# Transformer layer with ternary feed-forward weights: transposes on TensorE, projections one head ahead, row sums in column groups

## The edit

- y1, q1 and q2 are transposed by TensorE with an identity matrix into PSUM, eight blocks of 128 x 128 at a time, and copied out by ScalarE (for y1 by VectorE and ScalarE). The DMA transposes are gone. The banks for the output projection and the feed-forward matmuls are six instead of eight.
- K and Q are projected one head ahead: two buffers of each instead of three; the first stage projects head 0 only, and head 14 has fills for head 15.
- The norms are made in units 8 to 11 and 14 to 17 of a head, with square, matmul and reduction in three successive units.
- The row sums are made every second unit. For queries from 512 on, key tile kt uses columns 32*(kt%4) on of the array (ones of 32 columns, PSUM partitions from 32*(kt%4)). VectorE splits the partial sums into two bf16 parts, and two matmuls add them up (`total_sums`).
- Output weights are loaded in quarters, one after each store of an attention output; `tq` has four buffers instead of two; `wq_n` is fp8.

```diff
 def fill_halves(hd, i):
-    if hd >= 14:
+    if hd >= 15:
         return []
 # sync: load of x no longer interleaved with dma_start_transpose of y1t, q1st, qt (all removed)
 # sync, vector
-                        in_=tq[u % 2][:]).then_inc(qz_spilled[u % 2], 16)
+                        in_=tq[u % 4][:]).then_inc(qz_spilled[u % 4], 16)
 # gpsimd
-        wv_load(0)
         wkq_load(0)
+        wv_load(0)
+        e.wait_ge(ln1_stats, 10)
         wkq_load(1)
-        wkq_load(2)
-                e.dma_start(out=wo[0][:], in_=wol[0]).then_inc(wo_ld[0], 16)
-                e.dma_start(out=wo[1][:], in_=wol[1]).then_inc(wo_ld[1], 16)
-            if hd == 14: ... wo[2], wo[3], bo_b, xr_load(0), xr_load(1)
                 o_store(4 * hd + qb)
+                if 12 <= hd < 15:
+                    wo_load(hd - 12, qb)      # a quarter, 128 x 2048
 # vector
+        def split_sums(hq):                   # at the first unit of the next query block
+            e.wait_ge(pv_mm, hd * NU + UNITS.index((qb, 2 * qb + 1)) + 1)
+            e.tensor_copy(out=s_hi[0:n, :], in_=sum_bank(hq)[0:n, :])
+            e.drain()
+            e.tensor_tensor(out=s_lo[0:n, :], in0=sum_bank(hq)[0:n, :], in1=s_hi[0:n, :],
+                            op=ALU.subtract).then_inc(sum_split, 1)
 # scalar
+        def tr_out(job, dst, half, t):
+            e.wait_ge(tr_mm, job + 1)
+            e.activation(out=dst...[:, 8 * half:8 * half + 8, t * 128:(t + 1) * 128],
+                         in_=TRB[6 + job % 2], func=ACT.Identity, bias=0.0, scale=1.0).then_inc(tr_evac, 1)
 # tensor, attention
-            for kt, q0, n, off in unit_parts(qb, p):
-                e.matmul(sum_bank(hq)[:, q0:q0 + n], ones_bf[:], p_t[g % 3][:, off:off + n],
-                         start=(kt == 0), stop=(kt == 2 * ns - 1))
+            if p % 2 == 1:
+                for u, pp in ((g - 1, p - 1), (g, p)):
+                    for kt, q0, n, off in unit_parts(qb, pp):
+                        grp = 0 if qb == 0 else 32 * (kt % 4)
+                        first = kt == 0 if qb == 0 else kt < 4
+                        last = kt == 2 * ns - 1 if qb == 0 else kt >= 2 * ns - 4
+                        e.matmul(sum_bank(hq)[grp:grp + 32, q0:q0 + n], ones_bf[:, 0:32],
+                                 p_t[u % 3][:, off:off + n], start=first, stop=last)
+        def total_sums(hq):                   # after the first unit of the next query block
+            n = 32 if hq % 4 == 0 else 128
+            e.wait_ge(sum_split, hq + 1)
+            e.matmul(sum_bank(hq), ones_bf[0:n, :], s_hi[0:n, :], start=True, stop=False)
+            e.matmul(sum_bank(hq), ones_bf[0:n, :], s_lo[0:n, :], start=False, stop=True).then_inc(sum_mm, 1)
-            h = hd + 2
+            h = hd + 1
-                if i >= 12 and hd < 14:
+                if hd + 1 < H and i in NORM_AT:      # (8, 9, 10, 11, 14, 15, 16, 17)
 # tensor, transposes
+        def transpose_8(job, src, k):
+            if job >= 2:
+                e.wait_ge(tr_evac, job - 1)
+            for c in range(8):
+                mm = e.transpose(out=TRB[6 + job % 2][:, c, :], in_=src[:, (8 * k + c) * 128:(8 * k + c + 1) * 128],
+                                 identity=ident[:])
+            mm.then_inc(tr_mm, 1)
 # up-projection
+                if j >= 6 and t >= 2:
+                    q2_transposes(4 * b + t - 2, j - 6)
 # down-projection
+                        if r == 0 and c == 16 and t < 2:
+                            q2_transposes(4 * b + 2 + t, 0)
                     mm.then_inc(dn_mm, 1)
+                    if r == 0 and t < 2:
+                        q2_transposes(4 * b + 2 + t, 1)
+                    if b < 3 and (r, t) in Q1_PUT:   # ((0, 3), (1, 1), (1, 3), (2, 1))
+                        q1_transposes(4 * (b + 1) + Q1_PUT.index((r, t)))
```

More of the change, by code:

```diff
@@ L37 @@
 ST_SLOTS = 5 * NU
-QZ_FROM = 5 * NU + 14
+TOT_AT = 5 * NU + 4
+QZ_FROM = TOT_AT + 2
 QZ_SLOTS = 14 * NU - QZ_FROM
@@ L42 @@
 Q1_AT = (6, 8, 10, 12)
+Q1_PUT = ((0, 3), (1, 1), (1, 3), (2, 1))
+NORM_AT = (8, 9, 10, 11, 14, 15, 16, 17)
 def unit_parts(qb, p):
@@ L157, in build_core @@
     vg = [at("vg0", 81920, NT * 512, BF16), at("vg1", 98304, NT * 512, BF16)]
[L158 to L161, removed]
+    kh = [at(f"kh{i}", 114688 + 4096 * i, S, BF16) for i in range(2)]
+    qh = [at(f"qh{i}", 122880 + 4096 * i, S, BF16) for i in range(2)]
+    wk = [at(f"wk{i}", 131072 + 4096 * i, DC * 128, BF16) for i in range(2)]
+    wq = [at(f"wq{i}", 139264 + 4096 * i, DC * 128, BF16) for i in range(2)]
     p_t = [at(f"pt{i}", 163840 + 2048 * i, 1024, BF16) for i in range(3)]
@@ L167, in build_core @@
     wbuf = [at(f"wbuf{i}", 184320 + 4096 * i, WU) for i in range(4)]
-    wq_n = at("wq_n", 200704, WU, BF16)
+    wq_n = at("wq_n", 200704, WU, F8)
+    s_hi = at("s_hi", 201728, 512, BF16)
+    s_lo = at("s_lo", 206848, 512, BF16)
     tq = [at(f"tq{i}", 202752 + 1024 * i, WU, F8) for i in range(4)]
     xt = [at("xt0", 98304, D), at("xt1", 106496, D), at("xt2", 184320, D), at("xt3", 192512, D)]
-    y1t = [at("y1t0", 122880, D, BF16), at("y1t1", 135168, D, BF16)]
+    y1t = [at(f"y1t{i}", 147456 + 4096 * i, D, BF16) for i in range(4)]
     tri_f = at("tri_f", 163840, 256)
     wo = [at("wo0", 65536, DC * 512, BF16), at("wo1", 81920, DC * 512, BF16),
-          at("wo2", 0, DC * 512, BF16), at("wo3", 16384, DC * 512, BF16)]
+          at("wo2", 147456, DC * 512, BF16), at("wo3", 0, DC * 512, BF16)]
     ob = [at(f"ob{i}", 32768 + 16384 * i, H * 512, BF16) for i in range(2)]
@@ L179, in build_core @@
     x2t = [at(f"x2t{i}", 131072 + 4096 * i, D, BF16) for i in range(2)]
-    xr = [at(f"xr{i}", 139264 + 8192 * i, D) for i in range(2)]
-    bo_b = at("bo_b", 155648, D)
+    xr = [at(f"xr{i}", 16384 + 8192 * i, D) for i in range(2)]
+    bo_b = at("bo_b", 139264, D)
     x2in = [at(f"x2in{i}", 98304 + 4096 * i, D, BF16) for i in range(2)]
@@ L193, in build_core @@
           [at("qt2", 73728, D, BF16), at("qt3", 77824, D, BF16)]]
+    with nc.psum_tensor("psT", [128, 8192], BF16) as tr_handle:
+        PST = tr_handle
+    TRB = [PST[:, i * 1024:(i + 1) * 1024].rearrange("p (c f) -> p c f", f=128) for i in range(8)]
     PSA = es.enter_context(nc.psum_tensor("psA", [128, 2048], F32))
@@ L214, in build_core @@
     ln1_applied = sem("ln1_applied")
-    y1_tr = [sem(f"y1_tr{i}") for i in range(2)]
+    y1_mm = sem("y1_mm")
+    y1_lo = sem("y1_lo")
+    y1_hi = sem("y1_hi")
     wv_ld = [sem(f"wv_ld{i}") for i in range(4)]
-    wk_ld = [sem(f"wk_ld{i}") for i in range(3)]
-    wq_ld = [sem(f"wq_ld{i}") for i in range(3)]
+    wk_ld = [sem(f"wk_ld{i}") for i in range(2)]
+    wq_ld = [sem(f"wq_ld{i}") for i in range(2)]
     bv_ld = sem("bv_ld")
@@ L233, in build_core @@
     pv_mm = sem("pv_mm")
+    sum_split = sem("sum_split")
+    sum_mm = sem("sum_mm")
     sum_read = sem("sum_read")
@@ L243, in build_core @@
     qz_done = sem("qz_done")
-    qz_spilled = [sem(f"qz_spilled{i}") for i in range(2)]
+    qz_spilled = [sem(f"qz_spilled{i}") for i in range(4)]
     wo_ld = [sem(f"wo_ld{i}") for i in range(4)]
@@ L262, in build_core @@
     q1_done = sem("q1_done")
-    q1_tr = sem("q1_tr")
+    tr_mm = sem("tr_mm")
+    tr_evac = sem("tr_evac")
     up_mm = sem("up_mm")
@@ L267, in build_core @@
     q2_done = [sem(f"q2_done{i}") for i in range(2)]
-    q2_tr = [[sem(f"q2_tr{i}{k}") for k in range(2)] for i in range(2)]
     dn_mm = sem("dn_mm")
@@ L282, in masks_before, with norm_index, ffn_bank, q1_job @@
         return 2 * (4 * hd + qb) + (p - 2 * qb)
-    def norm_index(hd, n):
-        return 16 + 8 * hd + n
+    def norm_index(h, n):
+        return 8 * h + n
+    def ffn_bank(gu):
+        return BANK[(4 * NT + gu) % 6]
+    def q1_job(n, k):
+        return 2 * n + k if n < 4 else 24 * (n // 4) + 2 * (n % 4) + k
+    def q2_job(n, hf, k):
+        return 8 + 24 * (n // 4) + 4 * (n % 4) + 2 * hf + k
+    def y1_block(t, half):
+        return y1_fm[:].rearrange("p (c s) -> p c s", s=S)[:, 8 * half:8 * half + 8, t * 128:(t + 1) * 128]
     def sync_prog(e):
-        for i in range(4):
-            e.dma_start(out=xt[i][:], in_=x_in[i * 128:(i + 1) * 128, :]).then_inc(x_ld[i], 16)
         for i in range(NT):
[L293 to L299, removed]
+            if i >= 4:
+                e.wait_ge(ln1_applied, i - 3)
+            e.dma_start(out=xt[i % 4][:], in_=x_in[i * 128:(i + 1) * 128, :]).then_inc(x_ld[i % 4], 16)
+        e.wait_ge(ln1_applied, NT)
         def unit_load(u, ring):
@@ L345, in sync_prog @@
             if i in Q1_AT:
-                n = Q1_AT.index(i)
-                q1_transpose(n)
-                x2in_load(n + 2)
+                x2in_load(Q1_AT.index(i) + 2)
         for b in range(4):
[L351 to L359, removed]
             for t in range(4):
@@ L393, in wkq_load, with wo_load @@
         def wkq_load(h):
[L394 to L399, removed]
+            if h >= 2:
+                e.wait_ge(k_mm, kq_index(h - 2, 3) + 1)
```

(221 more changed lines are left out.)

146 lines of the change are left out of this document (72 added, 74 removed).

## The computation

```python
# per sequence: S = 2048, D = 2048, 16 heads of 128, feed-forward width 4096
y = layernorm(x)
Q, K, V = (y@Wq.T + bq)*c, (y@Wk.T + bk)*c, y@Wv.T + bv     # c = 128 ** -0.25
P = softmax(where(causal, Q@K.T, -inf))                      # per head
x = x + layernorm(concat_heads(P@V) @ Wo.T + bo)
h = layernorm(x)
h = act_quant(h) @ weight_quant(w_up).T                      # 8 bits per row; weights -1, 0, 1 times mean|w|
h = square(relu(h))
x = x + layernorm(act_quant(h) @ weight_quant(w_down).T)
```

## Baseline

| | before |
|---|---|
| time, median of 3 | 2415.54 us (2413.65 to 2420.53) |
| the profiled execution's own time | 2421.56 us |
| its span, slowest core (5) | 2419.9 us |
| PE busy | 2205.2 us, 91% |
| VectorE (DVE) busy | 1296.2 us, 54% |
| ScalarE (ACT) busy | 673.5 us, 28% |
| granted TensorE clock, eight cores | 0.984 to 0.990 |
| moved by DMA | 381.58 MB, 158 GB/s |

### Its profile

How to read it: one execution, slowest core, us unless ns; L and a number is a source line. 1 busy time by engine, 2 the same in 40 slices (tenths; PEclk the granted TensorE clock), 3 DMA queues, 4 the chain that set the end, 5 groups by cost and what they waited for, 6 DMA issues and landing times.

```text
span 2419.9 us, 30376 instructions; the slowest of 8 cores (2392.0 to 2419.9 us)
## 1 busy us (share of the span) xinstructions
PE 2205.2 (91%) x10242; PEld 988.8 (41%) x10242; DVE 1296.2 (54%) x1997; ACT 673.5 (28%) x897; POOL 162.2 (7%) x292
## 2 busy tenths in 40 slices
PE   0999999989999989896879999999999999999998
PEld 0344444434444344342324444444444444444443
DVE  2446666643566556663633699546516641853423
ACT  2424343334333333432453212111111101110111
POOL 1000000000001000000000001110000000000000
PEclk9999999999999999998999999999999999999999
DMA  9957776683454755557582775649626842944361
GB/s 200 252 114 189 208 217 202 200 221 86 123 150 133 165 145 152 144 133 173 151 185 101 219 201 174 187 104 176 178 82 140 173 164 80 186 127 140 91 170 70
DMA packets 232484, 381.58 MB, mean 158 GB/s; under 512 B 144880, under 2 KB 161296, under 8 KB 225040
## 3 DMA queue, kind: packets, MB, share of 16 engines
q1 hardware_dynamic: 197632, 234.92, 37.0%
q0 software_dynamic: 34704, 144.74, 23.6%
HBM read 329.27 MB, written 50.33 MB: 157 GB/s over the span
## 4 chain that ended last, share of the span: by engine, by line
PE 70%; DMA 8%; DVE 8%; DVEq 5%; issue 4%; SPq 2%; ACT 2%; ACTq 0%; POOL 0%; POOLq 0%
PE psB L893 14%; PE psA L1079 9%; PE psB L1094 9%; PE psA L1094 9%; PE psB L1079 9%; PE psB L902 5%; DMA t_sp<-tq 3%; PE psA L946 3%; PE psA L1049 3%; PE psB L974 3%; PE psB L977 2%; PE psB L1049 2%; DMA wbuf<-wffl 2%; SPq L294 2%; DVEq L558 2%
## 5 line engine op out<-in xcount | busy, mean ns | idle before, releaser
L810 ACT ACTIVATE pt<-psA,negC 128x1024 bf16<-128x1024 f32 (+1 forms) x320 | 314.1, 984 | 534.7 <-PE psA L946 529.5
L893 PE MATMUL psB<-y_fm,wq 128*128 128x512 bf16 x1024 | 242.9, 386 | 38.7 <-DVE qh L525 34.3
L893 PE MATMUL psB<-y_fm,wk 128*128 128x512 bf16 x1024 | 238.9, 382 | 9.7 <-DVE nrm L536 5.9
L1094 PE MATMUL psA<-wst,q2fm 128*128 128x512 fp8e4 x1024 | 224.2, 381 | 3.1 <-DMA q2fm<-qt 3.1
L1079 PE MATMUL psA<-wst,q1fm 128*128 128x512 fp8e4 x1024 | 223.6, 379 | 2.3 <-DMA wst<-t_sp 2.3
L1079 PE MATMUL psB<-wst,q1fm 128*128 128x512 fp8e4 x1024 | 223.6, 379 | 0.0
L1094 PE MATMUL psB<-wst,q2fm 128*128 128x512 fp8e4 x1024 | 222.3, 379 | 0.0
L974 PE MATMUL psB<-pt,ones_bf 128*128 128x512 bf16 (+3 forms) x640 | 173.4, 353 | 42.0 <-DVE nrm L536 15.6
L561 DVE SCALAR_TENSOR_TENSOR tq<-wbuf,th_w,wq_n 128x1024 fp8e4<-128x1024 f32 x128 | 164.3, 1284 | 73.6 <-DMA t_sp<-tq 56.1
L902 PE MATMUL psB<-wv,y_fm 128*128 128x512 bf16 x768 | 181.3, 379 | 4.0 <-DVE qh L525 3.8
L977 PE MATMUL psB<-pt,vg 128*128 128x512 bf16 (+3 forms) x640 | 173.2, 353 | 0.0
(11 more groups left out here) (112 smaller groups left out, 2129.5 us busy)
## 6 DMA issues: line engine op xcount, KB each, us to landing
wbuf<-wffl SPq DMA_DIRECT2D x256, 512.0 KB, 4.9
wst<-t_sp POOLq DMA_DIRECT2D x128, 512.0 KB, 5.0
xt<-x SPq DMA_DIRECT2D x16, 1024.0 KB, 6.4
t_sp<-tq SPq DMA_DIRECT2D x128, 128.0 KB, 2.9
xr<-x POOLq DMA_DIRECT2D x16, 1024.0 KB, 8.6
out<-hb SPq DMA_DIRECT2D x16, 1024.0 KB, 3.9
wv<-wvl POOLq DMA_DIRECT2D x16, 512.0 KB, 20.4
wk<-wkl POOLq DMA_DIRECT2D x16, 512.0 KB, 7.9
```

Source lines behind the costliest of these rows:

```text
L810: e.activation(out=p_t[g % 3][:, 0:w], in_=S2[g % 2][:, 0:w], func=ACT.Exp, bias=negC[:, hd:hd + 1], scale=1.0).then_inc(exp_done, 1)
L893: mm = e.matmul(bank, w[:, c * 128:(c + 1) * 128], y1_fm[:, c * S + r * 512:c * S + (r + 1) * 512], start=(c == 0), stop=(c == DC - 1))
L1094: mm = e.matmul(BANK[gu % 8], q2fm[c // 16][:, (c % 16) * 512 + t * 128:(c % 16) * 512 + (t + 1) * 128], wslice(si, c % 8), start=(c == 0) ...
```

## Measured

The edit cost 2.3% of the run time.

The changed kernel takes 2471.29 us (median of 4; 2470.39 to 2472.69) against 2415.98 us: 1.0227 times as long, 95% interval 1.0209 to 1.0245. The forecast was 2365 us. In all that follows, times and profiles are those of undisturbed executions; the repeated runs of some kernels also held disturbed ones, which are left out.

The account below looks back on a forecast made before the run. PE was taken to set the end nearly everywhere, so added PE work in feed-forward is paid in full. Terms -43 -40 -22 -20 -10 +75 +10 gave -50, from 2415.5 to about 2365 us, range 2318 to 2412.

Parts of the forecast that it names:

- the rest: Outside row sums and transposes: savings of 40 us on norm waits, 22 on q evacuations, 20 at the start, 10 from projections.
- Row sums in column groups: Attention, queries 512 to 2047: sums fall from 117 us to 46 with losses, plus 28 for totalling matmuls; 43 us less.
- strongest rival: Matmuls of different column groups run one after the other: sums save nothing, totals add 28 us, 2436 us; slower given 0.10.
- Start and last heads: Start: 20 us net saved on waits for DMA transposes; one head's projections moved to head 14's idle time, 10 saved.
- Norm waits: Norm matmuls wait 44.8 us for their squares; with square, matmul and reduction in different units about 40 us go.
- Spill stores and output weights: 34.3 us of waits for q evacuations, VectorE held by a spill store; four tq buffers and weights in pieces save 22.
- Transposes in full stages: 768 transposes outside the start, charged at a weight load's 98 ns each: 75 us added.
- Waits of transposes: Waits for quantized rows and evacuations, with tighter ordering and six banks instead of eight, add 10 us.

## Review

### Why the prediction was wrong

It forecast 2365 us (faster); the kernel took 2471.3 us instead of 2416.0. The main cause of the slowdown is shown: transposing the quantized activations q1 and q2 on TensorE instead of by DMA costs 67.2 us (with only that undone the kernel took 2404.1 us). The second is the new way of the row sums, 26.7 us (with only that undone, 2444.6 us). With both undone the kernel took 2379.9 us, about 35 us under the one before.

The main cause of the slowdown is not the main error of the forecast. The forecast had charged 85 us for these transposes and their waits, 18 more than they cost. It missed by 106 us because of two other things: the row sums, forecast to save 43 us, cost 26.7, which is 70 us; and the rest, forecast to save 92 us, saved about 35, which is 57 us. (These add up to within 3 us.)

- **Row sums in column groups, 43 us saved: the step that failed with the wrong sign.** The matmuls do run side by side, four in 0.34 us instead of 0.86; so the way out that the prediction named as its strongest rival (2436 us), that they run one after the other, did not happen. What was put at nothing is what VectorE has to do for it: it splits the partial sums, 128 instructions of 0.69 us, 88 us, at the head of its list for a query block, ahead of masks and norms that PE needs. Those instructions alone, put into the kernel with the old row sums, made it 43.4 us longer (2488.0 against 2444.6 us), and PE's waits grew where a mask or a norm stands right behind them: from 4.6 to 20.3 and from 5.5 to 18.8 us. Also small in the forecast, 8 us for all losses: a change of PE into and out of 32 columns costs about 0.2 us, some 33 us for 160 groups (an estimate: 94 groups at the full clock show 0.31 us instead of 0.216 ahead of the group and 0.33 instead of 0.216 in it). All that the new way does beside the split won 16.7 us, against the 43 forecast.
- **Start and last heads, 30 us saved: failed.** Taking head 1's projections (27.6 us) out of the first stage shortened it by 4.5 us only, from 184.3 to 179.8: PE waited 56.2 us for the normalized y1 rows, and its granted clock over the stage was 0.92 instead of 0.99. Head 14, which now has these projections, got longer by 19.3 us. Together that is 15 us lost instead of 30 saved; no run puts the projections back, so this cause is argued from the stages and not shown. The transposes of y1 are not the reason: with these alone back on DMA the kernel took 2478.0 us, 7 us more. Which part of the layer norm sets the pace of the y1 rows was not tested.
- **Norm waits, 40 us saved: held only without the new row sums.** The 44.8 us of waits for squares are gone. But PE waited 31.8 us for norms where it waited 21.5 before, and 46.4 us for masks where it waited 15.5. All three together fell from 81.8 to 78.2 us; with the old row sums put back (12.4 for norms, 36.1 for masks) they fell to 48.5. No run undoes the new place of the norms alone.
- **Spill stores and output weights, 22 us saved: held in size.** Head 12, where PE had its wait of 20.8 us, went from 86.5 to 62.6 us, and VectorE's 56.1 us of waiting for the store of quantized weights are gone. No run tells the four `tq` buffers from the output weights in pieces.
- **Transposes in full stages, 75 us: right in kind, mis-sized.** The prediction charged 768 transposes with 98 ns each, the duration of one weight load. The transposes' weight loads have that duration too, but they overlap one another, and the transposes take 56 ns from start to start: 704 in the feed-forward stage are 39.4 us, its whole loss (887.0 to 926.4 us). The other 64 would be 3.6 us. The Trainium skill, page "TensorE: Matmul & The Clock Gate", section "Wait — 56ns, not 53.3ns?", gives 55.6 ns for back-to-back matmuls of 128 columns at the full clock; by that, the trace agrees. The same page's "Part 4: PE-mode transpose" gives about 275 ns for a transpose in one kernel. The profile, too, has means of 219 to 266 ns for one transpose here, but they overlap, and the stage got longer by the 56 ns between starts.
- **Waits of transposes, 10 us: too small.** PE runs its program in order. The output projection's four transposes of q1 stand right behind a row tile, while VectorE still normalizes and quantizes: up to 5.4 us of waiting each (21.1 in all), and then a stretch at the lower of the two clock levels, 1.2 GHz: 32 matmuls took 8.27 us instead of 6.91. The stage grew from 223.3 to 255.6 us; moving the transposes one row tile later, with nothing removed, brought it to 229.2, and the kernel to 2443.5. Before the change PE was busy for 221.3 of the 223.7 us of this stage.

The sum, and so the range of 2318 to 2412 us around it, held no cost on VectorE and no loss at the start or in head 14.

### What to carry to other kernels

Work that DMA does beside a full TensorE cost it next to nothing here (TensorE waited 3.1 us for transposed rows in the 890 us of feed-forward); put on TensorE it cost its full stream, and a wait in front of it held all matmuls behind, so place such a matmul well behind its producer. When a trick saves streams of TensorE, count what it adds to the engine that feeds TensorE's next inputs, and where in that engine's order it stands: here 88 us of VectorE's time, ahead of what TensorE needed next, cost 43 us. In a stage where TensorE waits anyway, the same transposes were a small gain, about 7 us.

### What the runs showed of the hardware

- Four matmuls with 32-column weights in different column groups start 3 to 4 ns apart by the records and take 0.33 us for 512 columns to the start of the next matmul, against 0.86 for four full ones, 2.6 times as fast. The Trainium skill, page "TensorE: Matmul & The Clock Gate", section "Part 3: Packing small matmuls — row/col tiling", gives starts about 4 ns apart and 2.38 times for three such tiles; on the starts the trace agrees, and no run here has a group of three. The changes between full matmuls and a group take about 0.1 us each way (0.09 in, 0.12 out), so that a group of four costs 0.42 us in the stream.
- Bf16 transposes of 128 x 128 between long matmuls start every 56 ns, and the granted clock of the feed-forward stage with 704 of them stayed at 1.00.
- A short wait can cost twice. Behind each wait of 5.2 to 5.4 us for q1, the granted clock was 0.5, the lower level, during the 16 transposes, which then took 1.66 us instead of 0.89 to the next matmul. Time at the lower level went from 0 to 23.9 us in the output projection and from 3.4 to 27.3 us in the first stage. In attention it was 46.1 us before the change, 47.8 us after it, and 20.5 us with the old row sums put back.
